# A graph network in five passes: other lists of node tiles for the gathered sums

### What does this kernel compute?

```python
def layer0(h):   # pass l0
    agg = segment_sum(h[src], dst, N)
    return relu(layernorm(relu((h*(1+eps) + agg) @ W1.T + b1) @ W2.T + b2 + h) * gamma + beta)

def conv(h, Wl, bl, Wr, scale):   # layer 1 calls it twice: l1a (128 -> 256), l1b (256 -> 128)
    agg = segment_sum(l2norm(h)[src], dst, N)         # with a loop edge added to each node
    return l2norm(l2norm(agg) * norm(h) * scale @ Wl + bl + h @ Wr)

def layer2(z):   # pass l2
    msgs = z[dst] @ Wd + z[src] @ Ws + edge_weight[:, None] * ww + bm
    agg = segment_max(msgs, dst, N)
    return relu(z @ W1a + agg @ W1b + b1) @ W2 + b2

def layer3(X):   # pass l3
    msg = where(edge_type == 0, X[src] @ W_data.T + b_data, X[src] @ W_control.T + b_control)
    return relu(segment_sum(msg, dst, N) + X @ W_self.T + b_self)

for layer in (layer0, layer1, layer2, layer3):
    x = layernorm(x + layer(x))
```

### Which lines change?

The lists of gathered tiles change: l0 and l1a gather 17 tiles (before 15), l1b 28 (before 24), l3 22 (before 24). The typed counts for l3 are made for 27 tiles (before 25), so l2 has 216 units in place of 200; they are spread over chunks 3 to 199, so that 19 chunks hold two units. In such a chunk TensorE does the second unit after the transposes back. A ring of four scratch buffers becomes three, and a small table moves into it, for room.

```diff
-FEW = (1, 5, 8, 12, 15, 18, 21, 25, 28, 31, 34, 38, 41, 44, 46)
-MANY = tuple(sorted(FEW + (3, 9, 11, 17, 23, 27, 32, 42, 47)))
-GATHERED = {"l0": FEW, "l1a": FEW, "l1b": MANY, "l3": MANY}
+FEW = (1, 4, 7, 10, 13, 16, 18, 21, 24, 27, 30, 33, 36, 38, 41, 44, 46)
+MORE = tuple(sorted(FEW + (3, 12, 23, 32, 47)))
+MANY = tuple(sorted(MORE + (9, 15, 20, 26, 35, 40)))
+GATHERED = {"l0": FEW, "l1a": FEW, "l1b": MANY, "l3": MORE}
 COUNTED = tuple(j for j in range(NT) if j not in FEW)
-TYPED = tuple(j for j in range(NT) if j not in MANY)
+LEFT = tuple(j for j in range(NT) if j not in MANY)
+TYPED = tuple(j for j in range(NT) if j not in MORE)
...
-TYPED_FROM = 3
+TYPED_FROM, TYPED_UNTIL = 3, 200
+JUNKS = 3
...
-def typed_unit(c):
-    n = c - TYPED_FROM
-    return divmod(n, UNITS) if 0 <= n < UNITS * len(TYPED) else None
+def typed_at(unit):
+    return TYPED_FROM + unit * (TYPED_UNTIL - TYPED_FROM) // (UNITS * len(TYPED))
+
+def typed_units(c):
+    return [divmod(unit, UNITS) for unit in range(UNITS * len(TYPED)) if typed_at(unit) == c]
...
         steps(k.slots[c][2])
-        if p.regular and typed_unit(c):
-            tensor_typed_counts(k, *typed_unit(c))
+        for i, u in typed_units(c)[:1] if p.regular else ():
+            tensor_typed_counts(k, i, u)
         T.wait_ge(k.sem("l2_scanned"), c + 1)
...
         t.then_inc(k.sem("l2_back"), 1)
+        for i, u in typed_units(c)[1:] if p.regular else ():
+            tensor_typed_counts(k, i, u)
         steps(k.slots[c][3])
...
-        if p.regular and c + 2 >= TYPED_FROM and (c + 2 - TYPED_FROM) % 2 == 0:
-            vector_typed_one_hots(k, (c + 2 - TYPED_FROM) // 2)
+        for i, u in typed_units(c + 2) if p.regular else ():
+            if u % 2 == 0:
+                vector_typed_one_hots(k, 4 * i + u // 2)
...
-        if p.regular and typed_unit(c):
-            scalar_typed_counts(k, *typed_unit(c))
+        for i, u in typed_units(c) if p.regular else ():
+            scalar_typed_counts(k, i, u)
...
-    earlier = {"l1a": 0, "l1b": len(COUNTED[i % n::n]), "l3": len(COUNTED[i % n::n]) + len(TYPED[i % n::n])}[p.layer]
+    earlier = {"l1a": 0, "l1b": len(COUNTED[i % n::n]), "l3": len(COUNTED[i % n::n]) + len(LEFT[i % n::n])}[p.layer]
...
-        k.WCNT, k.WSTI = sb("win_start", [P, WSETS]), sb("win_record_index", [P, WSETS], I32)
+        k.WCNT, k.WSTI = k.JUNK.rearrange("p q c -> p (q c)").bitcast(F32)[:, 0:WSETS], k.JUNK.rearrange("p q c -> p (q c)").bitcast(I32)[:, P:P + WSETS]
```

More of the change, by code:

```diff
@@ L574, in scalar_squares @@
     for q, j in enumerate(gtiles(g)):
-        if q >= 4:
-            A.wait_ge(n.sem, at0 + q - 3)
-        t = A.activation(k.JUNK[:, q % 4, 0:width], src(j), ACT.Square, accum_out=k.SS[:, which, j:j + 1])
+        if q >= JUNKS:
+            A.wait_ge(n.sem, at0 + q - JUNKS + 1)
+        t = A.activation(k.JUNK[:, q % JUNKS, 0:width], src(j), ACT.Square, accum_out=k.SS[:, which, j:j + 1])
         if q + 1 < GROUPS[g]:
@@ L1110, in vector_typed_one_hots @@
     V = k.nc.vector
-    if quarter >= 4 * len(TYPED):
-        return
     i, part = divmod(quarter, 4)
@@ L1421, in sync_l2 @@
     for c in range(NCH):
-        if p.regular and typed_unit(c - 2) and typed_unit(c - 2)[1] == UNITS - 1:
-            store_typed(typed_unit(c - 2)[0])
-            load_keys(typed_unit(c - 2)[0] + 2)
+        for i, u in typed_units(c - 2) if p.regular else ():
+            if u == UNITS - 1:
+                store_typed(i)
+                load_keys(i + 2)
         if c + 2 < NCH:
@@ L3230, in build @@
         k.HT = sb("ht", [P, GMAX * H2])
-        k.JUNK = sb("junk", [P, 4, H2], BF16)
+        k.JUNK = sb("junk", [P, JUNKS, H2], BF16)
         k.FLAG = sb("irregular", [1, 1], I32)
@@ L3312, in build @@
         k.WHIGH, k.WTYPE, k.WLOW = (scratch[:, 512 + n * 1024:512 + (n + 1) * 1024].bitcast(I32) for n in range(3))
-        k.SPANT = sb_[:, 7360:7360 + len(MANY) * SPAN].bitcast(I32)
+        k.SPANT = sb_[:, 7300:7300 + len(MANY) * SPAN].bitcast(I32)
         k.KT1 = sb_[:, 7840:7840 + PAIRS].bitcast(BF16).rearrange("p (c d) -> p c d", d=2)
```

### Where does the old version spend its time?

How to read it: one execution, slowest core, us unless ns; L and a number is a source line. 1 busy time by engine, 2 the same in 40 slices (tenths; PEclk the granted TensorE clock), 3 DMA queues, 4 the chain that set the end, 5 groups by cost and what they waited for, 6 DMA issues and landing times.

```text
span 3985.6 us, 59682 instructions
## 1 busy us (share of the span) xinstructions
PE 3172.4 (80%) x22100; PEld 2233.4 (56%) x22100; DVE 1699.5 (43%) x3978; ACT 953.7 (24%) x2526; POOL 2320.2 (58%) x2287
## 2 busy tenths in 40 slices
PE   3688888888898898887577777777787775888887
PEld 2344444555577777776455655555665552544444
DVE  6456655223231221212355656555666552332323
ACT  1455564232220111111122222222222220000000
POOL 3666552656526666662565666655666534777775
PEclk6899999999999999998677888877778776988898
DMA  5444444666656666664333333333333337655564
GB/s 152 139 175 164 161 172 166 198 195 211 194 173 197 204 209 207 210 197 145 86 98 98 106 103 103 103 94 104 104 93 101 100 96 264 202 195 188 185 202 128
DMA packets 281639, 620.38 MB, mean 156 GB/s; under 512 B 58811, under 2 KB 192964, under 8 KB 273798
## 3 DMA queue, kind: packets, MB, share of 16 engines
q1 hardware_dynamic: 177222, 376.81, 27.6%
q0 software_dynamic: 102400, 238.30, 21.2%
q10 hardware_dynamic: 1728, 1.38, 0.1%
HBM read 472.17 MB, written 144.12 MB: 155 GB/s over the span
## 4 chain that ended last, share of the span: by engine, by line
PE 59%; issue 16%; DVE 9%; another core or an unknown queue 6%; ACT 6%; POOL 2%; DMA 2%; DVEq 1%; SPq 0%; ACTq 0%; POOLq 0%
PE banks L1716 27%; PE banks L1189 6%; PE banks L440 6%; PE banks L528 4%; PE banks L1735 3%; PE banks L1208 3%; PE banks L1737 3%; POOL ring_of_rows L1783 2%; PE banks L503 2%; PE banks L1184 2%; PE banks L1832 1%; PE banks L1103 1%; ACT arena L1355 1%; DVE arena L467 1%
## 5 line engine op out<-in xcount | busy, mean ns | idle before, releaser
L1716 PE MATMUL banks<-arena 128*128 128x384 bf16 (+1 forms) x9457 | 1561.6, 314 | 143.6 <-issue 123.4
L1716 PEld LDWEIGHTS banks<-arena 128*128 128x128 bf16 x9457 | 922.4, 100 | 626.9 <-issue 230.4
L490 POOL DMA_INDIRECT arena<-tab_l,ring_of_rows x831 | 822.0, 989 | 595.2 <-PE banks L1189 297.5
L440 PE MATMUL banks<-arena 128*128 x1758 | 418.1, 345 | 331.3 <-issue 133.7
L1783 POOL DMA_INDIRECT ring_of_rows<-message_pieces,span_sources x432 | 467.5, 1082 | 250.3 <-issue 114.2
L1783 POOL DMA_INDIRECT arena<-h_pieces,span_sources x432 | 418.7, 969 | 304.5 <-issue 96.9
L440 PEld LDWEIGHTS banks<-arena 128*128 128x128 f32 x1758 | 324.3, 240 | 394.3 <-issue 393.0
L467 DVE TENSOR_TENSOR arena<-arena,banks 128x129 f32 x879 | 251.5, 286 | 510.0 <-PE banks L440 315.4
L1761 DVE TENSOR_TENSOR arena<-iota_bf,span_targets 128x768 bf16<-128x768 bf16 x234 | 129.9, 557 | 792.6 <-remote 343.8
L1783 POOL DMA_INDIRECT ring_of_rows<-x_pieces,span_sources x270 | 299.8, 1111 | 213.8 <-PE banks L1735 135.7
L1783 POOL DMA_INDIRECT ring_of_rows<-l_pieces,span_sources x270 | 265.2, 982 | 231.0 <-PE banks L1735 94.9
(11 more groups left out here) (246 smaller groups left out, 3056.6 us busy)
## 6 DMA issues: line engine op xcount, KB each, us to landing
arena<-edge_counts SPq DMA_DIRECT2D x84, 896.0 KB
arena<-edge_counts SPq DMA_DIRECT2D x84, 672.0 KB
edge_counts<-arena SPq DMA_DIRECT2D x34, 1568.0 KB
typed_counts<-arena SPq DMA_DIRECT2D x25, 1568.0 KB
arena<-scan_mask SPq DMA_DIRECT2D x208, 128.0 KB
arena<-typed_counts SPq DMA_DIRECT2D x25, 896.0 KB
arena<-typed_counts SPq DMA_DIRECT2D x25, 672.0 KB
arena<-tab_l,ring_of_rows POOLq DMA_INDIRECT x831
```

The source lines that it names most:

```text
L440: T.matmul(place(s, k.bank[:n_banks], cols), k.OH[:, s % OH_RING, :], k.RG[:, bass.ds(base, cols)], start=True, stop=True).then_inc(p.prod ...
L490: k.nc.gpsimd.indirect_dma_start(k.RG3[:, i % p.ring, at:at + width], None, table, bass.IndirectOffsetOnAxis(ap=k.SRC[:, i:i + 1], axis=0) ...
L1716: t = T.matmul(k.bank[i % N_SUMS][:, 0:rows.shape[-1]], counts[:, s, :], rows, start=s == 0 and n == 0, stop=s == NT - 1 and n == len(term ...
```

### What were the times without the change?

| what | before |
|---|---|
| median of 3 runs (lowest to highest) | 3995.37 us (3965.43 to 4000.63) |
| profiled execution, its span | 3989.54 us, 3985.6 us |
| granted TensorE clock, mean | 0.872 |
| busy: TensorE, weight loads, VectorE, ScalarE, GpSimd | 3172.4, 2233.4, 1699.5, 953.7, 2320.2 us |
| gathers of l0, first to last start | 101.4 to 612.8 us, 270 |
| of l1a | 684.4 to 1108.9 us, 270 |
| of l1b | 1180.6 to 1832.1 us, 432 |
| of l3 | 3304.3 to 3966.7 us, 432 |

### What was expected?

TensorE and GpSimd were taken to share the bound, so swaps pay only where GpSimd has room. The terms 10 + 30 + 29 - 25 = 44 us off 3995 gave 3951 us, range 3905 to 3995.

### Did it help?

New time over old: 1.0342, so slower.

| | before | after |
|---|---|---|
| median (lowest to highest), 10 runs each | 3995.33 us (3965.43 to 4018.45) | 4131.29 us (4101.05 to 4155.84) |
| ratio of the runs, 95% interval | | 1.0342 (1.0300 to 1.0384) |
| profiled execution: span | 3985.6 us | 4115.7 us |

The change is slower by 136 us, where 44 us less were forecast.

What follows compares the result with a forecast made beforehand.

Steps and rivals of the forecast that it cites:

- The third pass, l1b: Third summing pass: four tiles swapped to gathering take 49 us from TensorE, but GpSimd becomes the limit, so 10 us off.
- The first two passes: l0 and l1a: 4.9 us per swapped tile, four times 20 us, plus perhaps 9 us for counts no longer made: 29 off.
- The last pass: l3, GpSimd nearest its limit: 36 fewer gathers would free 50 us, TensorE gets 31 us more; 30 us taken off.
- The term of 31 us for TensorE: l3: two more matrix tiles add 2 x (98 x 0.217 - 18 x 0.32) = 31 us, part of it waiting now.
- TensorE's prices: TensorE time per tile: l1b matrix 20.0 us, gathered 7.7 us; first two passes save 4.9 us per swapped tile.
- The fourth pass, l2: l2: 16 more units of 8 matmuls cost 7 us, stalls in 19 chunks with two units 18 us: 25 us added.
- The rival that was named: Whole kernel about 4047 us: l2 stalls 40, l3 pays 31, l1b loses 10 us; slower by over 1% given 0.08.

### Why was the prediction wrong?

The main cause: the number of gathers. A gathered tile costs 18 gather instructions on GpSimd, each of which lengthens the pass by about 1.25 us in three of the four summing passes, 22.5 us per tile, and the change adds eight such tiles and takes two away. Of the 130 us between the two profiles 95 us are those of the summing passes; 35 us are those of l2, which gathers as before. In l1a, l1b and l3 the length is a constant (155 to 174, 168 to 174 and 135 to 141 us) plus 1.25 us for each gather, over the old lists, the new ones, and the new ones with a sixth of the gathers left out (a run on another chip). This form was found after the fact, and between two lists a gather costs 0.9 to 1.4 us; with half of the gathers left out it no longer holds, since TensorE's work then sets the pass. Four tiles more in l1b are 72 gathers, 90 us (measured +83.6); two more in l1a 45 us (+41.7); two fewer in l3 -45 us (-51.6). With half of the gathers left out and TensorE's work unchanged, the changed kernel took 3708.94 us, 0.910 of the kernel before on the same chip. A third of the bytes (ratio 1.029), 24 buffers with that third (1.032), and half of the rows in each gather (1.031) left it about as slow as the change itself (1.034); with 7 buffers it was 1.014, a single run, with l1b no shorter (803 us). So it is the number of gathers. The new lists also put the gathered tiles in other places; no run changes the places alone.

Point by point:

- The third pass, l1b, was to gain 10 us because 504 gathers at 1.28 us would need 643 us against 432 at 1.51 us, 651 us. This is the step that failed. It took the 0.23 us between the bare pace (1.28 us) and the pace seen (1.51 us) as slack that a fuller GpSimd would use up. It is not: after the change the gathers still came 1.48 us apart, 745 us from the first to the last, and GpSimd's waits in the pass that end with a TensorE step or with what the profile calls remote went from 137 to 146 us. These waits did not shrink, so the 72 gathers more came on top of them. The waits before, then after (us in total, times, longest us):

```profile
POOL arena L1783 <- remote: 72.0, 52, 2.2
POOL arena L1783 <- PE banks L1737: 64.8, 62, 4.3
```

```profile
POOL arena L1793 <- PE banks L1747: 75.2, 76, 4.5
POOL arena L1793 <- remote: 70.4, 52, 2.7
```

- The first two passes were to gain 29 us. That sum priced only TensorE (4.9 us per tile) and did not ask what 36 more gathers cost. The passes took 41.7 us more (l1a) and 20.9 us more (l0). In l0 the constant is not constant (245 and 221 us), so there the gathers are one limit among others: half of the gathers left out made it 51 us shorter.
- The last pass was to gain 30 us from 36 fewer gathers against TensorE's two more tiles; it gained 51.6 us. The direction and the reason held. The term of 31 us for TensorE was the one mis-sized: at that pace TensorE had idle time for it, 130 us before and 76 us after.
- TensorE's prices were right where they could be seen. With half of the gathers left out of both kernels, the change took 17, 12 and 41 us off l0, l1a and l1b and put 22 us on l3, against 19, 10, 49 and 31 us in the sum (runs on two chips, on which the kernel before differs by 0.8%).
- The fourth pass, l2, was to lose 25 us to 16 more units and to chunks with two of them. The profiles differ by 35 us. With the units made for 25 tiles only it was 12 to 26 us shorter than in other kernels on the same chip, and on another chip the old and the new code lay 2 us apart (1465 and 1467 us). The size stays open.
- The rival that was named, 4047 us, added 40 us in l2, 31 us in the last pass and 10 us of saturated GpSimd in the third. It had the right engine, but an eighth of its price, and the last pass was faster, not slower.

Why TensorE's savings did not show although it was idle for only 12% of l1b before: what it saves turns into idle time and a lower clock. When two thirds of its work on gathered rows were left out, l1b took 799.4 us against 808.2 with that work on the same chip, with the clock at 0.80 in place of 0.90 and 244 us idle in place of 162.

What stays open is how the gathers hold TensorE. With 14 buffers it did not wait for rows: in l1b they lay landed for 12 us before their step (median, by the landing records that the trace holds, which are incomplete), GpSimd was ten gathers ahead (median), and 7, 14 or 24 buffers made 803, 798 and 818 us. TensorE stood still in the middle of a stretch of matmuls that has no wait in it, and these stops went away with half of the gathers. The timeline of the changed kernel shows them (start us, us, engine, line, what; in brackets the idle time before):

```profile
1499.10 0.59 PE L1726 MATMUL banks<-arena 128*128 128x256 bf16 x2 [0.35 <-issue]
1500.51 0.37 PE L1726 MATMUL banks<-arena 128*128 128x256 bf16 x1 [0.82 <-issue]
...
1501.91 4.00 PE L1726 MATMUL banks<-arena 128*128 128x256 bf16 x18 [1.03 <-issue]
...
1512.22 2.46 PE L1726 MATMUL banks<-arena 128*128 128x256 bf16 x21
```

A stretch is 21 matmuls, as in the last line, where they run through in 2.46 us; in the first three lines one stretch comes in pieces of 2, 1 and 18, with 0.8 and 1.0 us of idle time between. Idle time ahead of matrix and row matmuls with nothing to wait for was 105 us in l1b after the change, 52 us before it, and 7 us with half of the gathers.

The trace also shows when the stops come. Call gathers that start at most 1.6 us apart a run. Worked out over l1b of the changed kernel, TensorE stood still with nothing to wait for in under 1% of the first 5 us of such runs, in 11% of the time from 5 to 7.5 us, and in 41% of the time beyond; before the change it was under 1, 11 and 34%. A run had 6.5 gathers in the mean after the change, 4.9 before it and 1.9 with half of the gathers left out. So the stops come late in long runs of gathers, and more gathers go with longer runs. This is an order in time; that the run causes the stop, and by what, is not shown.

### What carries over to other kernels?

Price a choice between gathering and multiplying on both engines. Where gathers already come as densely as here (every 1.5 us or so), take one more at its bare distance (here 1.25 us, at 256 to 1536 bytes a row, and hardly less with half of the rows) on top of the waits that the pass already has; do not use those waits up as room. Read idle TensorE time against the clock: a shorter list of matmuls in a pass that something else paces comes back as a lower clock and more idle time. When an added instruction makes a pass longer by the same amount each time, check that amount over several lengths before explaining it.

### What did the runs show of the hardware?

- An indirect DMA of 128 rows took GpSimd 0.945 to 0.949 us (medians) at 256, 512, 768 and 1536 bytes per row, and about 0.90 us with 64 rows; from start to start 1.25 us, and 1.21 us with 64 rows.
- Dense gathers went with a slower TensorE: in l1b its idle time was 148 us with 504 gathers, 97 us with 420 and 24 us with 252, and its granted clock 0.89, 0.95 and 0.97, for the same instructions. Of the 148 us, 105 us had nothing to wait for. Such stops came late in runs of gathers: under 1% of the first 5 us of a run, 41% of the time beyond 7.5 us.
- TensorE's semaphore increments could come late and in a bunch. Four steps of l1b after the change whose last matmuls ended at 1422.67, 1423.00, 1423.33 and 1423.65 us (modelled ends) were counted at 1424.11, 1424.16, 1424.21 and 1424.26 us, and the gather that waited for the first of them began at 1424.37 us.
